# Sums of weight blocks made from units that stay in their tiles, instead of from blocks loaded again

## What was changed

The jobs and their loads go. In the second pair every unit of weights (`load_weights`) goes into one of eleven places: the four `w_raw`, three new tiles `w_more` in the room of the old job tiles, and four in `u3`, then X12, then X11 while those are not in use. A unit stays there until its sums are made in place by `job_sum`, four sums for each two units of columns, at fixed units after its load (`JOB_WHEN`); GpSimd stores them one unit later, and the place is loaded again when the store has landed. Blocks P1 and P4 have the identity added already, so the jobs' own additions of it go. In the two-level part a quarter of weights comes in one load of 1 MB instead of two halves; joins write the low-rank bank `p_ps` instead of a bank in the products' ring; and the eight "fix" transfers go to M6 (four) and M3 (four) instead of all to M6.

```diff
-    jobs = [(*halves[i], 0, unit(0, P3, 2) + 6 * i) for i in range(10)]
-    jobs += [(*halves[10 + i], 1, unit(1, P7, 2) + 8 * i) for i in range(2)]
-    jobs += [(*halves[12 + i], 2, unit(1, P4, 2) + 8 * i) for i in range(2)]
...
+    JOB_TILE = {js3: 0, js1: 4, js2: 6, js4: 2}
+    JOB_WHEN = {(js3, 0): 4, (js3, 1): 5, (js1, 0): 5, (js2, 0): 6, (js1, 1): 6, (js2, 1): 7, (js4, 0): 8, (js4, 1): 8}
+    job_sums = {}
+    for o in range(PRODUCTS):
+        for (k, e), late in JOB_WHEN.items():
+            job_sums.setdefault(min(unit(1, o, late), LAST - 1), []).append((o, k, e))
...
+    PLACES = RAWS + 3 + 4
...
-        def store_job(i, k):
-            o, h, _, _ = jobs[i]
-            tile, s, t = job_use(i, JOB_SUM[k])
-            pool.wait_ge(job_summed, job_no[i, k])
-            pool.dma_start(w_ops[o, k, :, h, :, :], tile).then_inc(job_stored[s][t], 16)
+        def store_job(o, k, e):
+            n = unit(1, o, JOB_TILE[k] + e)
+            pool.wait_ge(job_summed, job_no[o, k, e])
+            pool.dma_start(w_ops[FIRST_OF[o], k, :, 2 * e:2 * e + 2, :], w_tile(n)[:, :, :]
+                           ).then_inc(job_stored[place_of[n]], 16)
...
-        def load_job(i, t):
...
-            sp.dma_start(tile, half_of(block, row, col, h)).then_inc(job_loaded[s], 16)
+        def load_weights(n):
+            _, o, u = at(n)
+            i, region = place_of[n], region_of[n]
+            uses = place_uses[i]
+            before = uses[uses.index(n) - 1] if uses.index(n) else None
+            if before is not None and region_of[before] == region:
+                for pair in place_free(before):
+                    sp.wait_ge(*pair)
...
+            sp.dma_start(w_tile(n)[:, :, :], src).then_inc(w_loaded[i], 16)
...
-            for i, t in job_loads.get(n, []):
-                load_job(i, t)
+            if n + 3 in place_of:
+                load_weights(n + 3)
...
+        def job_sum(o, k, e):
+            n = unit(1, o, e)
+            a, b, c, d = (w_tile(n + u)[:, :, :] for u in (0, 2, 4, 6))
             if k == js3:
-                dve.wait_ge(*job_loaded_for(i, ta))
-                dve.wait_ge(*job_loaded_for(i, tc))
-                if o in (M1, M4):
-                    job_eye(a, h)
+                dve.wait_ge(w_ready, n + 4 + 1)
                 dve.tensor_tensor(a, c, a, ALU.subtract).then_inc(job_summed, 1)
...
-    fix_plan = [(4 + i // 4, i % 4 * 2, unit(M6, u)) for i, u in enumerate((4, 5, 6, 8, 9, 10, 12, 13))]
+    fix_plan = [(4 + i // 4, i % 4 * 2, unit(*at)) for i, at in enumerate(
+        ((M6, 4), (M6, 6), (M6, 8), (M6, 10), (M3, 2), (M3, 4), (M3, 7), (M3, 9)))]
...
-    join_at = {unit(M6, 0): 0, unit(M6, 2): 1, unit(M3, 13): 2, unit(M5, 2): 3}
+    join_at = {unit(M6, 0): 0, unit(M6, 2): 1, unit(M3, 13): 2, unit(M5, 1): 3}
...
-                for h in range(2):
-                    sp.dma_start(tile[:, h, :, :], half_of(block, i, j, h)).then_inc(w_loaded[q % WEIGHTS][h], 16)
...
+            sp.dma_start(wq[q % WEIGHTS][:, :, :], src).then_inc(w_loaded[q % WEIGHTS], 16)
...
         def join(i):
-            r = r_at["join", i]
-            for pair in r_ready(r):
-                pe.wait_ge(*pair)
...
-            out = r_ps[r % 2]
+            out = p_ps
```

More of the change, by code:

```diff
@@ L65 @@
 W_SUM = {M7: S3, M6: S2, M3: F3, M5: F5}
+FIRST_OF = {P1: M1, P2: M2, P7: M7, P6: M6, P4: M4, P3: M3, P5: M5}
 X_BLOCK = {M1: (0, 0), M2: (1, 0), M7: (0, 1), M6: (0, 0), M4: (1, 0), M3: (1, 1), M5: (1, 1)}
@@ L128, in one_level @@
     raw_of, raw_plan = {}, []
-    for n in range(LAST):
+    for n in range(PRODUCTS * UNITS):
         p, o, u = at(n)
@@ L225, in one_level @@
[L225 to L237, removed]
@@ L238, in one_level @@
-    job_no = {use: v + 1 for v, use in enumerate(use for n in sorted(job_sums) for use in job_sums[n])}
[L240 to L250, removed]
+    js3, js1, js2, js4 = range(4)
@@ new lines, in one_level @@
+    PLACES = RAWS + 3 + 4
+    IN_U3, IN_X12, IN_X11 = "u3", "x12", "x11"
+    place_of, region_of, place_uses = {}, {}, [[] for _ in range(PLACES)]
+    free = [unit(1, P1, 0) - 2] * RAWS + [unit(0, P4, 7)] * 3 + [0] * 4
+    for n in range(unit(1, P1, 0), LAST):
+        o, u = at(n)[1:]
+        k, e = next((k, u - first) for k, first in JOB_TILE.items() if u - first in (0, 1))
+        gone = max(min(unit(1, o, JOB_WHEN[k, e]), LAST - 1) + 2.5, min(unit(1, o, JOB_WHEN[LAST_READ[k], e]), LAST - 1) + 1)
+        best = None
+        for i in range(PLACES):
+            t = i - RAWS - 3
+            regions = [(0, LAST + 9, None)] if t < 0 else [
+                (unit(1, P1, 0) + (-2 if t < 2 else 2), unit(1, P7, 3 if t < 2 else 7), IN_U3),
+                (unit(1, P7, 1 if t < 2 else 2), unit(1, P5, 1), IN_X12), (unit(1, P5, 0) - 2 + t, LAST + 9, IN_X11)]
+            for begins, ends, region in regions:
+                key = region is None, free[i], i, region
+                if free[i] <= n - 3 >= begins and gone <= ends and (best is None or key[:3] < best[:3]):
+                    best = key
+        _, _, i, region = best
+        place_of[n], region_of[n] = i, region
+        place_uses[i].append(n)
+        free[i] = gone
@@ L293, in one_level @@
     with ExitStack() as last:
-        job = [last.enter_context(nc.sbuf_tensor(f"job{i}", [P, 4, 256], F32))[:, :, :] for i in range(3)]
-    job = [job] + [[x_raw[i][:, 2 * t:2 * t + 2, :].rearrange("p c n -> p (c n)")
-                    .rearrange("p (c n) -> p c n", c=4) for t in range(4)] for i in (X12, X21)]
+        w_more = [last.enter_context(nc.sbuf_tensor(f"w_more{i}", [P, 2, N], F32)) for i in range(3)]
     s2 = [u3[:, 4 + 2 * i:6 + 2 * i, :] for i in range(2)]
@@ L306, in one_level @@
     x_loaded = [[sem(f"x_loaded{i}{j}") for j in range(4)] for i in range(4)]
-    w_loaded = [sem(f"w_loaded{i}") for i in range(RAWS)]
+    w_loaded = [sem(f"w_loaded{i}") for i in range(PLACES)]
     w_stored = [sem(f"w_stored{i}") for i in range(RAWS)]
+    job_stored = [sem(f"job_stored{i}") for i in range(PLACES)]
     f_stored = [sem(f"f_stored{i}") for i in range(4)]
-    job_loaded = [sem(f"job_loaded{i}") for i in range(len(job))]
-    job_stored = [[sem(f"job_stored{i}{t}") for t in range(len(tiles))] for i, tiles in enumerate(job)]
     s2_stored = [sem(f"s2_stored{i}") for i in range(2)]
@@ L408, in w_tile, with w_came, sum_stored, place_free @@
             return x_raw[X21][:, 2 * j:2 * j + 2, :]
-        return w_raw[main_raw(n)]
+        if n in place_of:
+            i = place_of[n]
+            if i < RAWS:
+                return w_raw[i]
+            if region_of[n] is None:
+                return w_more[i - RAWS]
+            t = i - RAWS - 3
+            return {IN_U3: u3, IN_X12: x_raw[X12], IN_X11: x_raw[X11]}[region_of[n]][:, 2 * t:2 * t + 2, :]
+        return w_raw[main_raw(n)]
+    def w_came(n):
+        if n in place_of:
+            i = place_of[n]
+            before = len(raw_plan[i::RAWS]) if i < RAWS else 0
+            return w_loaded[i], 16 * (before + place_uses[i].index(n) + 1)
+        return w_loaded[main_raw(n)], 16 * (raw_of[n] // RAWS + 1)
+    def sum_stored(n):
+        i = place_of[n]
+        return job_stored[i], 16 * (place_uses[i].index(n) + 1)
+    def place_free(n):
+        _, o, u = at(n)
+        k, e = next((k, u - first) for k, first in JOB_TILE.items() if u - first in (0, 1))
+        return [sum_stored(n), (job_summed, job_no[o, LAST_READ[k], e])]
+    def region_free(i, region=None):
+        return place_free([n for n in place_uses[i] if region_of[n] == region][-1])
     def y_at(b, m):
@@ L422, in sum_kept, with job_kept @@
         return f_stored[u % 4], 16 * ((UNITS * (kind == F5) + u) // 4 + 1)
[L424 to L454, removed]
+    def job_kept(o, k, e):
+        return sum_stored(unit(1, o, JOB_TILE[k] + e))
     def gpsimd(pool, early):
@@ L581, in gpsimd @@
                 load_j(j_load_at[n])
-            for i, k in job_stores.get(n, []):
-                store_job(i, k)
+            for use in job_sums.get(n - 1, []):
+                store_job(*use)
             early(n)
@@ L602, in raw_free @@
             if raw_of[n] == r:
-                if (p, o) == (0, P1):
+                if o == P1:
                     sp.wait_ge(postsum_done, u + 1)
@@ L643, in store_kept @@
                          ).then_inc(f_stored[use % 4], 16)
-        def load_job(i, t):
[L646 to L654, removed]
-            else:
-                block = W[W_BLOCK[o]]
-            sp.dma_start(tile, half_of(block, row, col, h)).then_inc(job_loaded[s], 16)
+        def load_weights(n):
+            _, o, u = at(n)
+            i, region = place_of[n], region_of[n]
[4 more added lines that the diff above has]
+                    sp.wait_ge(*pair)
+            elif i < RAWS:
+                raw_free(max(r for r in range(len(raw_plan)) if r % RAWS == i))
+            elif region is None:
+                sp.wait_ge(*unit_end(unit(0, P4, 7)))
```

(143 more changed lines are left out.)

15 lines of the change are left out of this document (5 added, 10 removed).

## What the kernel has to compute

```python
# x: (8, 512, 2048) f32; W: 2048 x 2048; rank 16
x = x + einsum('bnr,bor->bno', einsum('bni,bri->bnr', x, B0[ids0]), A0[ids0])
x = x + einsum('bsi,io->bso', x, W) + einsum('bsr,bro->bso', einsum('bsi,bir->bsr', x, A1[ids1]), B1[ids1])
```

## The kernel as it stood

| what | value |
|---|---|
| time, median of 3 | 1443.02 us |
| profiled execution, its own time | 1451.56 us |
| its span | 1449.9 us |
| PE busy | 1329.0 us (92%) |
| DVE busy | 954.1 us (66%) |
| granted clock, mean | 0.961 |
| DMA | 350.93 MB, 242 GB/s over the span |
| loads into the job tiles | 24 from W, 16 from kept sums, 512 KB each |
| loads of kept sums into x tiles (jobs) | 16, 512 KB each |

### Its profile

One profiled execution on the slowest core, in us unless ns is written; L12 is line 12 of the kernel. 1 busy time (PEld: TensorE's weight loads), 2 busy tenths in 40 slices (PEclk: granted clock), 3 DMA queues, 4 the chain that ended last, 5 costly groups with the idle time before them and its releaser, 6 DMA issues.

```text
span 1449.9 us, 15615 instructions
## 1 busy us (share of the span) xinstructions
PE 1329.0 (92%) x5684; PEld 1084.3 (75%) x5684; DVE 954.1 (66%) x1041; ACT 459.2 (32%) x536; POOL 205.2 (14%) x360
## 2 busy tenths in 40 slices
PE   6999999989788899996979999999989779999796
PEld 4888888877566688875768888888868558888585
DVE  4355755357666676765565766887877477788685
ACT  3232223222122332230322343334334235433342
POOL 3101000120123110102211100010112210100022
PEclk9999999999989999998989999999999989999899
DMA  8865843399999877888896373597898998945367
GB/s 306 283 224 168 284 145 95 110 275 361 332 373 337 276 272 255 268 280 317 275 321 218 117 246 116 181 357 249 324 348 227 249 282 213 229 150 175 94 178 170
DMA packets 140575, 350.93 MB, mean 242 GB/s; under 512 B 17476, under 2 KB 67652, under 8 KB 139476
## 3 DMA queue, kind: packets, MB, share of 16 engines
q1 hardware_dynamic: 103876, 237.01, 49.2%
q0 software_dynamic: 36624, 112.94, 26.0%
HBM read 236.55 MB, written 114.36 MB: 242 GB/s over the span
## 4 chain that ended last, share of the span: by engine, by line
PE 61%; DMA 20%; DVE 10%; issue 3%; SPq 2%; ACT 2%; POOL 1%; DVEq 0%; POOLq 0%; ACTq 0%
PE ps L2397 29%; PE ps L1247 25%; DMA w_raw<-in_W 4%; DMA wq<-in_W 3%; DMA w_ops<-job 2%; DMA w_sum<-w_raw 2%; PE ps L1220 2%; PE ps L2355 2%; DMA stage_all<-c_kept 2%; DMA job<-in_W 2%; DMA w_raw<-w_sum 1%; DVE w_lo L892 1%; ACT w_hi L733 1%; DMA lr_raw_q<-lrw 1%; PE ps L1178 1%
## 5 line engine op out<-in xcount | busy, mean ns | idle before, releaser
L1247 PE MATMUL ps<-b_hi,w_hi 128*128 128x512 f32 x896 | 359.1, 401 | 55.7 <-DVE w_lo L892 51.8
L1247 PE MATMUL ps<-b_lo,w_hi 128*128 128x512 f32 x896 | 355.6, 397 | 0.0
L1247 PE MATMUL ps<-b_hi,w_lo 128*128 128x512 f32 x896 | 354.9, 396 | 0.0
L2397 PE MATMUL ps<-b_hi,w_hi 128*128 128x512 f32 x784 | 311.3, 397 | 20.7 <-DVE val L2263 6.8
L2397 PE MATMUL ps<-b_lo,w_hi 128*128 128x512 f32 x784 | 310.0, 395 | 0.0
L2397 PE MATMUL ps<-b_hi,w_lo 128*128 128x512 f32 x784 | 309.7, 395 | 0.0
L1247 PEld LDWEIGHTS ps<-b_hi,w_hi 128*128 128x128 f32 x896 | 172.7, 193 | 100.6 <-DVE w_lo L892 58.8
L733 ACT CAST w_hi<-w_raw 128x1024 fp32r<-128x1024 f32 x88 | 92.5, 1051 | 422.1 <-PE ps L1247 203.2
L892 DVE TENSOR_TENSOR w_lo<-w_raw,w_hi 128x1024 fp32r<-128x1024 f32 x88 | 107.7, 1224 | 166.4 <-ACT w_hi L733 166.3
L1247 PEld LDWEIGHTS ps<-b_hi,w_lo 128*128 128x128 f32 x896 | 172.4, 192 | 37.1
L1247 PEld LDWEIGHTS ps<-b_lo,w_hi 128*128 128x128 f32 x896 | 172.6, 193 | 35.9
(11 more groups left out here) (151 smaller groups left out, 1186.0 us busy)
## 6 DMA issues: line engine op xcount, KB each, us to landing
w_raw<-in_W SPq DMA_DIRECT2D x88, 512.0 KB, 7.6
w_raw<-w_sum SPq DMA_DIRECT2D x56, 512.0 KB, 5.6
wq<-w_ops SPq DMA_DIRECT2D x56, 512.0 KB, 5.6
xq<-in_xT SPq DMA_DIRECT2D x44, 512.0 KB, 5.7
w_ops<-job POOLq DMA_DIRECT2D x40, 512.0 KB, 5.9
out_y<-stage POOLq DMA_DIRECT2D x40, 512.0 KB, 6.5
x_raw<-in_xT SPq DMA_DIRECT2D x32, 512.0 KB, 7.1
job<-in_W SPq DMA_DIRECT2D x24, 512.0 KB, 8.3
```

The source lines that it names most:

```text
L1247: last = pe.matmul(bank[:, :], w[n % 2][:, c, t * P:(t + 1) * P], x[:, 2 * j + c, :], start=(j == 0 and c == 0 and w is w_hi and x is b_hi ...
L2397: last = pe.matmul(out, w[:, h, c, col:col + P], b[x], start=(po in (Q1, Q2, Q5, Q3) and c == 0 and i == 0), stop=(c == 3 and i == 2), ski ...
```

## Forecast, written ahead of the run

Where the change acts, the prediction took the kernel to be bound by transfers, not by TensorE. Its terms, 38 + 15 + 19 = 72 us off 1443, gave 1371 us, range 1342 to 1408.

## Measured

Run time went down by 4.5%.

The changed kernel takes 1383.13 us (median of 4 runs, 1376.52 to 1384.02) against 1443.91 us for the kernel before, measured beside it: a ratio of 0.9552, 95% interval 0.949 to 0.9614, some 61 us. 1371 us was forecast, in a range of 1342 to 1408.

The account below looks back on a forecast made before the run.

Parts of the forecast that it names:

- the step that the loads cost by what they put on the DMA engines and by who waited for them in order: Between about 310 and 735 us: 56 loads of 512 KB, 29 MB of 351, go; VectorE waits for them in order.
- 38 us from the stretch of 300 to 500 us: From 300 to 500 us: 38 of 47 us lost are given back, as 300 to 430 us loses loads and stores.
- full pace: TensorE's rate at full clock, 4.43 matmuls per us, from which the prediction counted the time lost in each stretch.
- 15 us from 600 to 750 us: From 600 to 750 us: half of the 29.5 us lost is given back, 15 us, since the stores crowd there.
- 19 us from the two-level part: Stall before 1181 us, one 38.3 us load of weights: 19 of 25 us given back, four of eight result stores moved.
- The other side that was named: Second pair: SyncE's ordered waits for stores stall seven products some 12 us each, 84 us more, 1455 us; slower 0.05.

## Afterwards

### Why the prediction was right, and where its terms were off

**The main cause.** The kernel became faster because the 56 loads of 512 KB for the jobs are gone: with the kernel before otherwise kept, and all but four of these loads left out, the time fell by 42 us (ratio 0.971) of the 61 us that the change brings (ratio 0.9552). They cost in two ways. The larger is the traffic itself: with the same loads issued into a buffer that nobody reads, 26 of the 42 us came back. The rest, 16 us, is ordered waiting: VectorE waited up to 10.7 us at a time for a load of a job, SyncE for the stores that freed the jobs' tiles (9.5 us in one piece of the chain), and the split of the next weights, for which TensorE waits, stood behind. One bound on that division: the unread copies went to HBM, so their traffic is not quite that of loads to SBUF.

**Which stretch, and how much.** The prediction was right in its direction, in the step that the loads cost by what they put on the DMA engines and by who waited for them in order, and in its range. All three terms of its sum (38 + 15 + 19 = 72 us) were off, and that their errors largely cancelled, so that the sum came within 11 us of the 61, is luck. (The lengths of products below come from two executions 69 us apart, so they add up to more than 61. P1 to P7 are products of the one-level part, M1 to M7 of the two-level part.)

- *38 us from the stretch of 300 to 500 us, taken as four fifths of what full pace would save.* Measured by product (P3, P5 and the next P1), 21 us. The loads were a part of what filled that stretch, not four fifths: in the changed kernel the DMA share is still 0.88 there, and the full-pace count still misses 26 of 200 us. Without the loads in the kernel before, P3, P5 and P1 took 174.2 us, with them 192.0, and in the changed kernel, where the stores are gone from there as well, 170.8. So moving the stores brought little; the loads brought most.
- *15 us from 600 to 750 us, half of what was lost, since the stores would crowd there.* Measured 30.5 us (P4 and P3 of the second pair), nearly all that was lost. The stores did not crowd: they land in a median of 3.0 to 5.5 us by tile, against 5.9 and 6.0 before, and the DMA share is 0.70. And a cause was missed: with all but four of the job loads gone, P4 still took 58.0 us at a DMA share of 0.65, since sums of three jobs fell between two splits on VectorE. With those sums cut to one column P4 took 48.7 us, as in the changed kernel (49.3), which makes at most two sums in a unit until its last product. So some 9 us of the loss came from VectorE's sums falling together, which the prediction did not name; that spreading them is what the changed kernel gains there is read from its trace, not tried alone.
- *19 us from the two-level part: the stall before 1181 us was read as one load of weights of 38.3 us behind a full queue, to be eased by moving four of the eight fixes.* The whole two-level part gained 16.3 us, but not in this way. TensorE waited 19.8 us in that stall, and only 2.4 us of it at the end of that load. The longest wait, 14.3 us, was for a fix: ScalarE's copy of it stood behind the split of other weights, whose load VectorE waited 16.5 us for. Moving fixes does end that wait (0.2 us in the changed kernel), but then ScalarE waits 12.6 us for a low-rank load, and TensorE's waits for the split of weights, which stands behind it, rise from 5.5 to 12.6 us. M6 gained 17.9 us, M4 lost 6.8, and M3 lost 1.8 to the fixes moved there: 9 us together. With all eight fixes put back into M6 the kernel took 1380.06 us, no more than with them spread. With the loads of weights in halves again it took 1381.41 us, with the joins back in the ring 1384.64 us. What makes the 9 us is open: it is none of these three alone, by more than the few us that the runs' intervals hide, and two undone together were not tried. M5 gained 7.0 us, and most of that is the joins: TensorE waited 4.6 us in M5 for a value of a join in all five kernels with joins in the products' ring, 0.5 us in the three with joins in the low-rank bank. The scatter of the kernel's time is too wide to show these 4 us.

**The other side that was named.** The prediction named one way to a slower kernel, that SyncE waits in order for stores that free the kept tiles, at a cost of some 12 us in each product of the second pair. It did not happen: its products P2, P6, P7, P4 and P3 took 47.6, 43.5, 47.5, 49.3 and 48.0 us, none longer than before, and P5 46.7, 1.3 us longer.

**What a stall costs beside itself.** Product P4 has 208 or 209 matmuls in every kernel. Before, TensorE was busy 51.9 us in it, at a granted clock of 0.88; after, 47.9 us at 1.00. So of the 19.5 us gained there 4 are clock. The clock was below its upper level of 2.4 GHz for a part of the product where TensorE had idled for 16.9 of 68.8 us, and at that level throughout where it idled for 1.4 of 49.3. A sum by full-pace matmul counts, as the prediction made it, has this in it.

**The length of the pieces.** With the loads of weights split into column halves of 1 KB pieces the hardware queue moved the same 207.64 MB in 95812 packets instead of 51124, took 46.3% of the engines' span instead of 44.0%, and the kernel was no slower. But only 51.4 MB changed their pieces: in the two traces 50176 packets of 1 KB took 53.8 ns each in the mean, and 6272 packets of 8 KB took 363.9 ns, or 45.5 ns per KB. So for the bytes that changed, the short pieces cost 18% more engine time. The Trainium skill, DMA: Bandwidth & Descriptors, section Specifications, puts the smallest transfer at line rate at 512 bytes; the trace does not agree that nothing is lost above that, since pieces of twice that length took 18% longer per byte than pieces of 8 KB.

### What to carry to other kernels

When the DMA engines are full, a load of data that is already on the chip a few microseconds earlier or later is worth removing for its bytes alone; keep the tile until all its uses are done. When an engine works through its instructions in order, side work that waits for a transfer should not stand ahead of the instruction that the bottleneck waits for, and side work without waits should be spread, one piece to a unit. Where a backlog of transfers stands, moving one of its members lets another one end the wait: size the gain by what is left in the queue, and by TensorE's own waits (2.4 us here), not by the length of the transfer that the chain shows (38.3 us).

### What was not expected of the hardware

Fifty-two transfers of 512 KB that nothing waited for cost 26 us of kernel time, in a kernel whose DMA share was 0.94 to 0.98 from P3 to P1 already without them. And the software queue's stores of 512 KB sped up without being changed: left where they were, but without the loads beside them, the stores from the job tiles landed in a median of 4.2 us instead of 5.9, and with the unread copies in 7.9.
